# A mixing, gating and expert kernel: the first mixing step by halves, another order of the gating, of the second layer's split and of the last experts

**Profile.** How to read it: one execution, slowest core, us unless ns; L and a number is a source line. 1 busy time by engine, 2 the same in 40 slices (tenths; PEclk the granted TensorE clock), 3 DMA queues, 4 the chain that set the end, 5 groups by cost and what they waited for, 6 DMA issues and landing times.

```text
span 109.9 us, 1974 instructions
## 1 busy us (share of the span) xinstructions
PE 99.1 (90%) x547; PEld 72.0 (66%) x547; DVE 73.1 (67%) x249; ACT 58.3 (53%) x133; POOL 77.6 (71%) x120
## 2 busy tenths in 40 slices
PE   4999899999999999999959999997999999999700
PEld 1334663765755659487747978856697988999600
DVE  2499849999999989798779624226936628844300
ACT  0569689695696999599584033406153434503000
POOL 7988786549779797047777777998376777377760
PEclk9999999999999999999999999999999999999985
DMA  2996459999999992305532683189931101001110
GB/s 64 357 343 213 157 143 320 314 289 198 236 371 417 419 358 76 95 6 192 171 130 86 175 280 116 48 223 285 295 87 43 39 33 38 28 12 51 35 37 22
DMA packets 17438, 18.70 MB, mean 170 GB/s; under 512 B 1921, under 2 KB 14338, under 8 KB 17428
## 3 DMA queue, kind: packets, MB, share of 16 engines
q1 hardware_dynamic: 15412, 14.39, 44.1%
q0 software_dynamic: 1440, 3.14, 8.5%
q10 hardware_dynamic: 576, 1.05, 3.0%
HBM read 11.11 MB, written 7.78 MB: 172 GB/s over the span
## 4 chain that ended last, share of the span: by engine, by line
PE 69%; POOL 14%; issue 7%; DVE 5%; POOLq 1%; ACT 1%; DVEq 0%
PE tk_banks L790 9%; PE ox_banks L942 8%; PE vr_banks L701 8%; POOL slots L462 7%; PE ox_banks L726 6%; POOL w1l L449 6%; PE tk_banks L717 4%; PE tk_banks L691 4%; PE vr_banks L709 3%; PE lin_banks L717 2%; PE lin_banks L709 2%; PE vr_banks L930 2%; PE vr_banks L933 2%; PE vr_banks L931 2%; PE lin_banks L771 2%
## 5 line engine op out<-in xcount | busy, mean ns | idle before, releaser
L475 POOL DMA_INDIRECT out<-room,work x20 | 19.5, 974 | 10.6 <-DVE room L1337 5.8
L462 POOL DMA_INDIRECT slots<-rows,slot x16 | 16.2, 1011 | 9.5 <-DVE slot L1206 5.0
L942 PE MATMUL ox_banks<-room,w_sb 128*128 128x320 f32 x48 | 14.2, 435 | 0.0
L502 ACT ACTIVATE work<-room,shift,rstd 128x128 f32<-128x128 f32 x21 | 8.8, 483 | 5.2 <-POOL shift L382 5.2
L790 PE MATMUL tk_banks<-warm,onesb 128*128 128x512 bf16 x31 | 9.8, 491 | 1.5 <-POOL warm L344 1.5
L942 PEld LDWEIGHTS ox_banks<-room,w_sb 128*128 128x128 f32 x48 | 8.6, 190 | 3.2 <-DVE room L1311 0.5
L1311 DVE TENSOR_SCALAR room<-vr_banks,par 128x320 f32<-128x320 f32 x11 | 6.0, 549 | 6.4 <-PE vr_banks L933 6.4
L449 POOL TENSOR_TENSOR w1l<-w_sb,w1h 128x512 fp32r<-128x512 f32 x8 | 9.9, 1283 | 0.0
L701 PE MATMUL vr_banks<-work,wt 128*128 128x512 f32 x16 | 8.8, 635 | 0.4 <-ACT work L523 0.4
L657 ACT ACTIVATE room<-vr_banks,par 128x320 f32<-128x320 f32 x11 | 5.8, 528 | 6.4 <-PE vr_banks L933 6.4
L726 PE MATMUL ox_banks<-wt,work 128*128 128x128 f32 x64 | 8.5, 276 | 0.0
(11 more groups left out here) (191 smaller groups left out, 255.2 us busy)
## 6 DMA issues: line engine op xcount, KB each, us to landing
w_sb<-w SPq DMA_DIRECT2D x8, 512.0 KB, 12.4
slots<-empty SPq DMA_DIRECT2D x5, 645.0 KB, 7.9
work<-slots SPq DMA_DIRECT2D x4, 325.0 KB, 5.8
room<-xs ACTq DMA_DIRECT2D x4, 256.0 KB, 4.5
room<-x SPq DMA_DIRECT2D x4, 256.0 KB, 4.7
wcat<-w_cat SPq DMA_DIRECT2D x8, 128.0 KB, 2.3
out<-rows SPq DMA_DIRECT2D x4, 256.0 KB, 2.6
work<-slots SPq DMA_DIRECT2D x3, 320.0 KB, 5.8
```

What stands on the lines that cost most here:

```text
L462: pool.indirect_dma_start(slots, bass.IndirectOffsetOnAxis(ap=slot[:, q, j:j + 1], axis=0), rows[:, q, j, :], None, bounds_check=TOP - 1, ...
L475: pool.indirect_dma_start(out, bass.IndirectOffsetOnAxis(ap=got[:, i, c, TOK:TOK + 1].bitcast(I32), axis=0), fin[:, i, c, :], None, bounds ...
L502: last = act.activation(nrm[:, n % 2, j, :], h[:, n % Q, j, :], ACT.Identity, bias=shift[:, n, j:j + 1], scale=rstd[:, n, j:j + 1])
L942: last = pe.matmul(bank[5][:, 0:CAP], w2_sb[:, e, n % FC, :], hid[e % 2][:, n % FC, :], start=(n % FC == 0), stop=(n % FC == FC - 1))
```

**Old kernel.**

- runs: 112.45, 112.3, 111.46 us, median 112.3
- the profiled execution: 111.95 us, its span 109.9 us
- instructions: 1974
- PE busy: 99.1 us (90% of the span), 547 matmuls
- POOL busy: 77.6 us (71%)
- DVE busy: 73.1 us (67%)
- ACT busy: 58.3 us (53%)
- transfers: 18.70 MB, mean 170 GB/s
- granted TensorE clock, mean: 0.984

**Computes.**

```python
def _time_mix_layer(x, ln_w, ln_b, Wk, Wv, Wr, Wo):       # two layers of it
    normed = _layer_norm(x, ln_w, ln_b)
    k, v = normed @ Wk.T, normed @ Wv.T
    r = sigmoid(normed @ Wr.T)                            # the receptance
    states = scan(lambda s, kv_t: 0.95 * s + 0.05 * kv_t, k * v)   # over time
    return x + (r * states) @ Wo.T

def _top1_gate(tokens, wg, capacity):                     # 8 experts, capacity 320
    gates = softmax(tokens @ wg)
    expert_idx = argmax(gates)
    pos = (running count of earlier tokens with the same expert)
    keep = pos < capacity
    ...

def reference(x, ...):                                    # x: 8 x 256 x 128
    x = x + mix_layers(rotate(x, deltat, amplitudes, frequencies))
    t = x @ weight[category of the batch row] + bias[category]
    for e in range(8):                                    # on the tokens kept for e
        out_e = relu(t_e @ w1[e] + b1[e]) @ w2[e] + b2[e]
    return x + combine(gate value, out_e)
```

**Change tried.** It has four parts. **First step by halves:** step 0 is normalised two tiles on ACT and two on POOL (step 1 too, by `on_act`), and its transposes, evacuation and v and k projections run in two halves of 256 tokens, one batch row each; four constant matmuls ahead of it go, and the eight `category_gate` matmuls move (one between the two halves' transposes, four behind `project_r(0)`, one in step 2's turn, two in step 3's, where before it was three, one, two, one and one). **Gating order:** at the end of mixing `post_x1`, `post_linear` and `post_before` stand ahead of the mixing matmuls that they stood behind, DVE places part 0 ahead of `times(7)`, `mix_out(7)` writes a bank of its own, so it doesn't wait for `residual(6)`, and ACT's conversions of the experts' first weights (`split_w1`) move around it. **Split second layer:** `post_low(2)` and `post_low(3)` come apart, the latter and `post_before(3)` between the sends, and DVE makes two of part 2's `goes` tiles ahead of placing part 3. **Experts:** the last quarter of `outer(1)` moves behind `gather_t(1)`; `back(5)` comes after one quarter of `hidden(6)` and not two; and DVE runs `finish(5)` ahead of both its `relu` steps of expert 6.

```diff
-WARM = 6
+WARM = 4
...
+BATCHES = [slice(0, BT // 2), slice(BT // 2, BT)]
...
+        mixed = [psO] * last_step + [psK]
...
+        def on_act(n):
+            return J // 2 if n < 2 else NORM_A
...
-                    pool.wait_ge(tp_ok, n - 1)
-                for j in range(NORM_A, J):
+                    pool.wait_ge(tp_ok, n)
+                for j in range(on_act(n), J):
...
-                for j in range(NORM_A):
+                for j in range(on_act(n)):
...
-            def normalize_first(half, tiles):
-                act.wait_ge(shift_ok, half + 1)
+            def normalize_first(tiles):
+                act.wait_ge(shift_ok, 1)
                 for j in tiles:
                     last = act.activation(nrm[:, 0, j, :], h[:, 0, j, :], ACT.Identity,
                                           bias=shift[:, 0, j:j + 1], scale=rstd[:, 0, j:j + 1])
-                if half == 1:
-                    last.then_inc(nrm_a, 1)
+                last.then_inc(nrm_a, 1)
+            def evac_xn_first(half):
+                act.wait_ge(tp_ok, half + 1)
+                if half == 0:
+                    act.wait_ge(par_in, 16)
+                act.activation(xn[:, 0, BATCHES[half]], psT[:, BATCHES[half]], ACT.Identity,
+                               bias=par[:, P_LNB:P_LNB + 1], scale=par[:, P_LNW:P_LNW + 1]).then_inc(xn_ok, 1)
...
-            normalize_first(0, range(J // 2))
+            normalize_first(range(on_act(0)))
             swap(2, range(1))
-            normalize_first(1, range(J // 2, NORM_A))
-            swap(2, range(1, 3))
-            evac_xn(0)
-            swap(2, range(3, J))
+            evac_xn_first(0)
+            swap(2, range(1, 2))
+            evac_xn_first(1)
+            swap(2, range(2, J))
...
                 if n == 7:
-                    split_w1(1)
+                    post_x1t(0)
                 evac_xn(n)
                 if n == 6:
                     split_w1(0)
-            post_x1t(0)
+            split_w1(1)
...
-            for e in range(EARLY_L, 6):
+            for e in range(EARLY_L, 5):
                 split_w1(e)
-            post_x1t(2)
             post_exp(1)
             post_rows(1)
-            for e in range(6, E):
+            post_x1t(2)
+            for e in range(5, E):
                 split_w1(e)
+            act.wait_ge(ident_ok, 1)
+            act.activation(nident[:, :], identf[:, :], ACT.Copy, scale=-1.0).then_inc(nident_ok, 1)
             post_x1t(3)
             post_exp(2)
             post_rows(2)
             post_high(2)
-            act.wait_ge(ident_ok, 1)
-            act.activation(nident[:, :], identf[:, :], ACT.Copy, scale=-1.0).then_inc(nident_ok, 1)
+            post_low(2)
             post_exp(3)
             post_rows(3)
             post_high(3)
-            post_low(2)
             post_low(3)
...
+            def transposes_first(half):
+                if half == 0:
+                    pe.wait_ge(nrm_a, 1)
+                    pe.wait_ge(ident_ok, 1)
+                else:
+                    pe.wait_ge(nrm_p, 1)
+                    pe.wait_ge(xn_ok, 1)
+                for j in range(J)[HALVES[half]]:
+                    last = pe.transpose(psT[:, j * 128:(j + 1) * 128], nrm[:, 0, j, :], identf[:, :])
+                last.then_inc(tp_ok, 1)
+            def project_first(half):
+                if half == 0:
+                    pe.wait_ge(wt_in[0], 16)
+                pe.wait_ge(xn_ok, half + 1)
+                some = BATCHES[half]
+                v = pe.matmul(psV[:, some], wt[:, 0, 1, :], xn[:, 0, some], start=True, stop=True)
+                k = pe.matmul(kv[0][:, some], wt[:, 0, 0, :], xn[:, 0, some], start=True, stop=True)
+                if half == 1:
+                    v.then_inc(v_mm, 1)
+                    k.then_inc(k_mm, 1)
...
-                if n >= 1:
+                if 1 <= n < last_step:
                     pe.wait_ge(res_ok, n)
                 for j in range(J):
-                    last = pe.matmul(psO[:, j * 128:(j + 1) * 128], y[:, n % 2, j * 128:(j + 1) * 128], wt[:, l, 3, :],
+                    last = pe.matmul(mixed[n][:, j * 128:(j + 1) * 128], y[:, n % 2, j * 128:(j + 1) * 128], wt[:, l, 3, :],
                                      start=True, stop=True)
                 last.then_inc(wo_ok, 1)
...
-            keep_warm(5)
-            transposes(0)
-            for b in range(3):
-                category_gate(b)
-            project_v(0)
-            project_k(0)
-            category_gate(3)
+            keep_warm(1)
+            transposes_first(0)
+            category_gate(0)
+            transposes_first(1)
+            project_first(0)
+            project_first(1)
             transposes(1)
             project_r(0)
-            for b in range(4, 6):
+            for b in range(1, 5):
                 category_gate(b)
             project_v(1)
             project_r(1)
@@ -839,7 +872,8 @@
                 transposes(n + 2)
                 mix_out(n)
                 if n < 2:
-                    last = category_gate(n + 6)
+                    for b in ((5,), (6, 7))[n]:
+                        last = category_gate(b)
                     if n == 1:
                         last.then_inc(wcg_mm, 1)
...
+            post_x1(0)
             transposes(7)
-            post_x1(0)
-            mix_out(5)
             post_bias(0)
             post_linear(0)
+            mix_out(5)
             project_v(7)
+            post_before(0)
             project_k(7)
-            post_before(0)
             post_x1(1)
             project_r(7)
-            mix_out(6)
             post_bias(1)
             post_linear(1)
+            mix_out(6)
+            mix_out(7)
+            post_before(1)
             post_x1(2)
             post_bias(2)
-            post_before(1)
-            mix_out(7)
             post_linear(2)
             post_x1(3)
             post_bias(3)
+            post_before(2)
             post_linear(3)
-            post_before(2)
-            post_before(3)
-            for q in range(LATE, Q):
-                post_low(q)
             keep_warm(WARM, psX)
+            post_low(2)
...
-            def outer(e):
...
-            for q in range(LATE, Q):
-                send(q)
+            post_before(3)
+            send(2, 0)
+            send(2, 1)
+            post_low(3)
+            for j in range(2, J):
+                send(2, j)
+            for j in range(J):
+                send(3, j)
             gather_first()
             hidden(0)
             outer(0)
             hidden(1)
             back(0)
-            outer(1)
+            outer(1, hid_parts(1)[:3])
             gather_t(1)
+            outer(1, hid_parts(1)[3:])
...
-            hidden(E - 2, hid_parts(E - 2)[:2])
+            hidden(E - 2, hid_parts(E - 2)[:1])
             back(E - 3)
-            hidden(E - 2, hid_parts(E - 2)[2:])
+            hidden(E - 2, hid_parts(E - 2)[1:])
...
-            for n in range(1, NSTEP - 1):
+            for n in range(1, NSTEP - 2):
                 times(n)
                 scan(n)
                 residual(n - 1)
                 gate_y(n)
                 if n + 3 < NSTEP:
                     norm_stats(n + 3)
-                if n == 5:
-                    bias_low()
+            bias_low()
+            times(6)
+            scan(6)
+            gate_y(6)
             gate_choice(0)
-            times(7)
+            residual(5)
             gate_total(0)
             place(0)
+            times(7)
             scan(7)
-            residual(6)
             gate_y(7)
             gate_choice(1)
+            residual(6)
             gate_total(1)
             place(1)
             residual(7)
             gate_choice(2)
-            gate_max(3)
             gate_total(2)
             place_sel(2)
-            gate_dif(3)
             gate_sum(2)
             place_pos(2)
-            gate_key(3)
             gate_value(2)
             place_over(2)
-            gate_first(3)
+            place_late(2)
             place_slot(2)
-            gate_hot(3)
-            place_late(2)
             send_to(2, 0)
-            place(3)
+            gate_choice(3)
+            send_to(2, 1)
+            place_sel(3)
+            gate_sum(3)
+            place_pos(3)
+            gate_value(3)
+            place_over(3)
             place_late(3)
-            for j in range(1, J):
-                send_to(2, j)
+            send_to(2, 2)
+            place_slot(3)
+            send_to(2, 3)
             for j in range(J):
                 send_to(3, j)
...
-            for e in (E - 3, E - 2):
-                relu(e, hid_parts(e)[1:2])
-                finish(e - 1)
-                relu(e, hid_parts(e)[3:])
-                if e == E - 3:
-                    gather_t(PAIRS - 1)
-                    rest_direct()
+            relu(E - 3, hid_parts(E - 3)[1:2])
+            finish(E - 4)
+            relu(E - 3, hid_parts(E - 3)[3:])
```

(43 more changed lines are left out.)

17 lines of the change are left out of this document (4 added, 13 removed).

**After the run.** New time over old: 0.993, so faster.

The changed kernel takes 111.0 us (median; eight of its nine runs lie between 110.86 and 111.27, and the ninth, at 249.37, is left out of the ratio), beside 111.7 for the kernel before on the same chip: a ratio of 0.993, with a 95% interval of 0.9903 to 0.9957. It is faster by 0.7 us, and within the per cent that was called no change. The forecast was 112.1. Of the 1.1 us between it and the measurement 0.6 is the base (the kernel before stood at 112.3 when the forecast was made and at 111.7 here; executions of it that lie that far apart are told of with the new order of the last experts alone), and the rest is the change, which earned more than the 0.18 of the sum. The profiled executions say the same: 111.95 before, 111.27 after, spans of 109.9 and 109.3.

A forecast was written before the change was run, and what follows sets the result against it. PE carried 69% of the chain of waits and POOL 14%. Gating order -0.9, first step +0.28 and last experts +0.44 summed to -0.18 us, 112.1 us on the median, with an 8-in-10 range of 110.3 to 113.3.

The forecast's parts named there:

- the 0.18 of the sum: Whole kernel: gating order -0.9, first step +0.28 and last experts +0.44 give -0.18 us.
- the term of 0.9: End of mixing: part 0's slot no longer waits for `times(7)`, so scatters, read and expert 2 come 0.9 us earlier.
- its largest gain of 1.25: Upper end of the gating order's gain: 1.25 us, if ACT's exponential is no limit.
- A: Whole kernel: reorderings earn what they can, 1.25 gating, free gate passes, 0.22 at the end; -1.47, 110.8 us; chance 0.28.
- C: Scatters gain nothing, the last staying at 68.08, and the two costs remain: +0.72, 113.0 us; chance 0.14.
- the mis-sized term: First step by halves: tiles -0.2, gates behind `project_r(0)`, wait for step 2's tiles and step 3's gates; +0.28 us together.
- The two-and-two tiles: Step 1's tiles, two each on ACT and POOL, are ready earlier than ACT's three: -0.2 us.
- the gates: First step: four gate matmuls for two behind `project_r(0)`, four more passes at 0.09 each, +0.36 us before `project_v(1)`.
- +0.44: Experts 5 and 6: PE reaches `back(5)` early, waits for ACT's copy of `outer(5)`, and everything behind moves by 0.44 us.
- The term's upper end: Last experts: +0.6 us, if the `relu` steps are also held up by `finish(5)`.
- B: PE's clock falls because constants go and PE pauses twice near step 1; +2.96, 115.1 us; chance 0.08.
- the marks: Signs: slot near 46.8, last scatter 67.5, expert 2 74.8, PE standing 0.4 before `back(5)`, later v projections in steps 2, 3.

The follow-up runs named there:

- the execution of 113.43: Profiled execution of the kernel before with only the new order of experts 5 and 6; it took 113.43 us, the kernel's median 112.02, ratio 1.0041.

**Why the prediction came out as it did.**

**The gating order: right in size, and in mechanism but for one row.** The slot moved by 0.93, though the mixing steps ended 0.02 later, for the term of 0.9; putting `times(7)` back made it 1.50 later. The exponential ended at 45.66 for 45.63 foreseen, but it was hardly what came last: DVE ran without an idle bracket up to the sum of exponentials, which begins 0.17 behind the row before it, against 0.09 in the kernel before and with `times(7)` back. So the exponential held it by some 0.08. The rest is DVE's own list, where `residual(5)` (44.80, 0.68 us) now stands between the choice and the placing; the sum did not count it, and its largest gain of 1.25 was out of reach. That two limits fell together made the 0.9 come out so well, which is luck in part. Rivals A's 1.25 and C's nothing are both refuted. What the sum left out is behind it: the distance from the last scatter's issue to the tokens is 6.23 against 6.01 before, so that expert 2 gained 0.77 of the 0.99. That distance lies between 5.97 and 6.25 in the other kernels too (apart from the execution of 113.43, in which PE itself was late), without following an edit, so no part of the change is charged with it.

**The first step: the mis-sized term,** +0.28 forecast. In the trace `project_v(3)` is 0.05 and the end of the mixing steps 0.02 later (40.53 to 40.55), and alone the edit moved the time by a ratio of 0.9993. The two-and-two tiles gave their 0.2, as foreseen, and the gates cost 0.46 (0.82 for eight passes, 0.36 for four), 0.1 more than foreseen. What failed is that the step took POOL's shift as fixed. The timelines of DVE and POOL before, and of DVE after:

```profile
11.90 0.34 DVE L1050 SCALAR_TENSOR_TENSOR room<-room,ac 128x128 f32<-128x128 f32 x1
11.91 1.24 POOL L379 TENSOR_TENSOR rstd<-veps,mhalf 128x4 f32<-128x4 f32 x1
```

```profile
12.74 0.35 DVE L1090 SCALAR_TENSOR_TENSOR room<-room,ac 128x128 f32<-128x128 f32 x1 [0.80 <-ACT room L501]
```

POOL's power of step 1 was the only one of seven that took 1.24, the others 1.03 to 1.05, and it lay beside DVE's rotation of step 2 (11.90, 0.34 us, two inputs in SBUF). The changed order of ScalarE's scalings leaves DVE idle there from 11.94 to 12.74; the power took 1.04, step 1's transposes came 0.37 earlier and not 0.20, and step 2's tiles 0.13 earlier. With the scalings alone moved, and with them DVE's work at the power's start, it took 1.03. The Trainium skill, "SBUF — State Buffer", section "SBUF: two separate sides", says that a GpSimd operation reading SBUF and a DVE operation with two SBUF inputs lock each other out of a shared port pair. The 0.2 point that way, but the traces agree with it only in part: the rotation at 12.74 runs beside the last 0.23 us of the changed kernel's power, and neither was longer than elsewhere (0.35 and 1.04). So it is shown that DVE's work at the power's start costs the 0.2, and not by which port or by which of its instructions (statistics stand beside the rotation).

**The last experts: right in size, and a wait short in cause.** +0.44 was forecast; from `hidden(6)` to `direct` it is 95.29 - 92.56 = 2.73 us against 2.32 with the old order, so the tensor engine's step measured 0.41, and the whole stretch grew by 0.38, in the changed kernel and alone. The row of `back(5)` shows only 0.18 of it as idle. The starts show the rest: `back(5)` begins 1.02 behind `hidden(6)`, where the old order had its next pass at 0.67, and the pass behind it comes 0.31 and not 0.24 later. So a stall is read from the starts and not from the bracket alone. What the step missed is that its cause isn't PE's order alone: with PE's list old the stretch stays at 12.40, because DVE's first tile of expert 6, behind `finish(5)`, then makes `direct` wait. The term's upper end had named that wait, as one on top of the other; in the changed kernel PE's stall hides it.

**What was not in the sum.** From expert 2 to `hidden(6)` it is 18.14 us before and 17.94 after. The other ten lie between 17.9 and 18.2 with the change's orders and without, so this 0.2 is not ascribed to an edit. With 0.09 less behind POOL's last issue the accounts close: -0.77 - 0.20 + 0.38 - 0.09 = -0.68 = 111.27 - 111.95. That is 0.50 beyond the sum's -0.18: 0.37 up to the last scatter, mostly the start that did not cost its 0.28, 0.06 at the last experts and 0.29 that belong to no term, less the transfers' 0.22. That the change stayed within a per cent, as forecast, with one term of three mis-sized and 0.29 unforeseen, is luck in part.

**The rivals and the marks.** A needed three things: no cost at the start came true, 1.25 from the gating and a free end did not, and its 110.8 is reached only with the old last experts (110.75), from a base 0.6 lower than A's. B did not happen: of the changed kernel's runs on record none has a mean clock below 0.984. The section of the Trainium skill on psum-queue depth-cycling ("TensorE: Matmul & The Clock Gate") describes a swing of which the lengths of PE's matmuls show nothing in the changed kernel. The clock did fall with the old gating order, at another place and without the change's pauses. Of the marks that were set, the slot (46.8 foreseen, 46.50 found), the last scatter (67.5, 67.09) and expert 2 (74.8, 74.62) all lie earlier by what the start did not cost, less the transfers' 0.2. Two marks spoke against the term of the start: step 2's v projection came 0.13 earlier (20.81 against 20.94) and not later, and the mixing steps ended only 0.02 later. The distance from expert 2 to POOL's last issue grew, from 30.2 to 30.4, as the term of the end needs.

**What to carry to other kernels.**

Where one engine's in-order list feeds a queue that then runs without a pause, look in that list for an instruction that waits for something the queue does not need: moving it behind started the queue 0.93 us earlier, for 0.9 read off beforehand, and with it put back the gain is gone. Ask also what else the new order puts ahead of that place, as `residual(5)` here. An edit of two engines' orders around one hand-over is tried as a whole and by halves: here each half alone was as bad as both or worse, and only the old pair was good. Before a duration of a neighbouring engine is taken over into a sum, ask whether the edit changes what runs beside it.

**What the runs showed of the hardware.**

POOL's power of 128x4 took 1.23 or 1.24 us where DVE rotated a tile (two inputs in SBUF) from its start on, and 1.03 to 1.05 in all other places, before, after and with that DVE work moved away; a rotation beside its last 0.23 us did not lengthen it. From SP's issue of the first read of the scattered table to the tokens at PE it took 3.26 to 3.64 us in the eleven profiled executions in which PE was there in time, though no edit touched that read: a spread of 0.4, larger than the term for the start. With the old gating order 23 of 84 executions had a mean granted TensorE clock of 0.972 to 0.976 and took about 0.9 us longer (112.5 against 111.7), with the new one none of 60; the one that was profiled had a granted 0.50 from 58.00 to 60.70.
